# The loop for left-over edges, moved between the third and the fourth chunk of gathered rows

### What is the reference?

```python
h = (x_flat @ W_gat).reshape(M, HEADS, NUM_EXPERTS)
src = jnp.concatenate([edge_index[0], loops])
dst = jnp.concatenate([edge_index[1], loops])
a_src = (h * att_src).sum(-1)
a_dst = (h * att_dst).sum(-1)
e = jax.nn.leaky_relu(a_src[src] + a_dst[dst], negative_slope=0.2)
e_max = jax.ops.segment_max(e, dst, num_segments=M)
ee = jnp.exp(e - e_max[dst])
denom = jax.ops.segment_sum(ee, dst, num_segments=M)
alpha = ee / (denom[dst] + 1e-16)
msg = h[src] * alpha[:, :, None]
agg = jax.ops.segment_sum(msg, dst, num_segments=M).reshape(M, HEADS * NUM_EXPERTS) + b_gat
...
topk_s, topk_i = jax.lax.top_k(scores, TOP_K)
```

### What was edited?

On GpSimd, the 56 gathers move ahead of the loop for left-over edges, which now follows them. On ScalarE and VectorE the loop becomes a function that is called in front of the last of the four chunks. The body of the loop is the same. On all three engines the read of `nleft_i` into a register and the branch move with it.

```diff
 # GpSimd
+            g.wait_ge(s["tab_out"], 16)
+            g.wait_ge(s["idx_ready"], 1)
+            for w in range(W):
+                g.indirect_dma_start(out=nb[:, w, :], ...)
             g.sem_inc(s["pause_step"], 1)
             g.wait_ge(s["left_known"], 1)
             rounds = g.value_load(nleft_i[0:1, 0:1], min_val=0, max_val=EPP)
             with g.If(rounds > 0):
                 ...
-            g.wait_ge(s["tab_out"], 16)
-            g.wait_ge(s["idx_ready"], 1)
-            for w in range(W):
-                g.indirect_dma_start(out=nb[:, w, :], ...)
             g.wait_ge(s["gate_ready"], 1)
 # ScalarE
-            rounds = act.value_load(nleft_i[0:1, 0:1], min_val=0, max_val=EPP)
-            with act.If(rounds > 0):
-                ...
+            def left_weights():
+                rounds = act.value_load(nleft_i[0:1, 0:1], min_val=0, max_val=EPP)
+                with act.If(rounds > 0):
+                    ...
             for n in range(EARLY, MIDDLE):
                 hidden(n)
             for c in range(WCH):
-
+                if c == WCH - 1:
+                    left_weights()
                 act.wait_ge(s["e_in"], c + 2)
 # VectorE
-            rounds = v.value_load(nleft_i[0:1, 0:1], min_val=0, max_val=EPP)
-            with v.If(rounds > 0):
-                ...
+            def left_over():
+                rounds = v.value_load(nleft_i[0:1, 0:1], min_val=0, max_val=EPP)
+                with v.If(rounds > 0):
+                    ...
             for c in range(WCH):
-
+                if c == WCH - 1:
+                    left_over()
                 ww, wc = slice(W_AT[c], W_AT[c + 1]), W_AT[c + 1] - W_AT[c]
```

More of the change, by code:

```diff
@@ L525, in _ @@
                     own_b(4 * blk + 4, blk + 1)
+            g.wait_ge(s["tab_out"], 16)
+            g.wait_ge(s["idx_ready"], 1)
+            for w in range(W):
+                g.indirect_dma_start(out=nb[:, w, :], out_offset=None, in_=tab_d,
+                                     in_offset=bass.IndirectOffsetOnAxis(ap=src_idx[:, w:w + 1], axis=0)).then_inc(s[f"nb_in{sum(w >= x for x in W_AT[1:])}"], 16)
             g.sem_inc(s["pause_step"], 1)
@@ L549, in _ @@
                         g.wait_ge(s["left_in"], n * 16 + 16)
-            g.wait_ge(s["tab_out"], 16)
-            g.wait_ge(s["idx_ready"], 1)
-            for w in range(W):
-                g.indirect_dma_start(out=nb[:, w, :], out_offset=None, in_=tab_d,
-                                     in_offset=bass.IndirectOffsetOnAxis(ap=src_idx[:, w:w + 1], axis=0)).then_inc(s[f"nb_in{sum(w >= x for x in W_AT[1:])}"], 16)
             g.wait_ge(s["gate_ready"], 1)
@@ L1096, in _ @@
             f(g2[:], g2[:], ACT.Exp).then_inc(s["exp_ready"], 1)
-            rounds = act.value_load(nleft_i[0:1, 0:1], min_val=0, max_val=EPP)
-            with act.If(rounds > 0):
[L1100 to L1105, removed]
+            def left_weights():
+                rounds = act.value_load(nleft_i[0:1, 0:1], min_val=0, max_val=EPP)
+                with act.If(rounds > 0):
+                    with act.Fori(0, rounds) as r:
+                        with act.Fori(0, 8 * (P // LW)) as c:
+                            n = r * (8 * (P // LW)) + c
+                            act.wait_ge(s["left_e"], n + 1)
+                            f(g1[:], g1[:], ACT.Exp).then_inc(s["left_exp"], 1)
+                            f(left_w, left_w, ACT.Exp).then_inc(s["left_exp"], 1)
             for n in range(EARLY, MIDDLE):
@@ L1580, in left_edges @@
                 assert done[0] == LEFT_COLUMN, done[0]
-            rounds = v.value_load(nleft_i[0:1, 0:1], min_val=0, max_val=EPP)
-            with v.If(rounds > 0):
[L1585 to L1595, removed]
+            def left_over():
+                rounds = v.value_load(nleft_i[0:1, 0:1], min_val=0, max_val=EPP)
+                with v.If(rounds > 0):
+                    with v.Fori(0, rounds) as r:
+                        ls = s["left_step"]
+                        v.max(out=m8[:], in_=keys[:]).then_inc(ls, 1)
+                        v.wait_ge(ls, r * LEFT_ROUND + 1)
+                        v.memset(pause[:, 1:2], 0.0).then_inc(ls, 1)
+                        v.match_replace(out=keys[:], in_to_replace=m8[:], in_values=keys[:], imm_value=0.0).then_inc(ls, 1)
+                        v.wait_ge(ls, r * LEFT_ROUND + 3)
+                        v.memset(pause[:, 1:2], 0.0).then_inc(ls, 1)
+                        with v.Fori(0, 8) as c:
+                            at = r * LEFT_ROUND + c * LEFT_COLUMN + 4
+                            left_edges(r * 8 + c, c, at)
             for c in range(WCH):
+                if c == WCH - 1:
+                    left_over()
                 ww, wc = slice(W_AT[c], W_AT[c + 1]), W_AT[c + 1] - W_AT[c]
```

### What does the profiler show before the change?

One profiled execution on the slowest core, in us unless ns is written; L12 is line 12 of the kernel. 1 busy time (PEld: TensorE's weight loads), 2 busy tenths in 40 slices (PEclk: granted clock), 3 DMA queues, 4 the chain that ended last, 5 costly groups with the idle time before them and its releaser, 6 DMA issues.

```text
span 691.8 us, 11185 instructions
## 1 busy us (share of the span) xinstructions
PE 530.0 (77%) x4093; PEld 340.1 (49%) x4093; DVE 590.7 (85%) x1225; ACT 322.1 (47%) x382; POOL 323.9 (47%) x198
## 2 busy tenths in 40 slices
PE   2758999999999994977777888888888978953200
PEld 2248798788898992522322333333333564642200
DVE  4999999889789859998688999889989657399997
ACT  2440413522213125788678687767777504323320
POOL 5034033022021000245678789779978707777104
PEclk9669999999999997995899999999999985555555
DMA  8300000000000001000000000000000000113000
GB/s 224 87 8 3 0 3 2 2 11 1 2 10 1 2 9 42 1 0 0 0 0 0 1 0 0 0 1 0 0 0 0 2 9 8 9 7 8 3 0 30
DMA packets 17696, 8.52 MB, mean 12 GB/s; under 512 B 14674, under 2 KB 16882, under 8 KB 17394
## 3 DMA queue, kind: packets, MB, share of 16 engines
q1 hardware_dynamic: 15858, 7.32, 3.9%
q0 software_dynamic: 1792, 0.58, 2.1%
HBM read 6.64 MB, written 1.25 MB: 11 GB/s over the span
## 4 chain that ended last, share of the span: by engine, by line
PE 46%; DVE 26%; issue 11%; ACT 9%; POOL 7%; DMA 1%; ACTq 0%; POOLq 0%; DVEq 0%; SPq 0%
PE ps L634 10%; PE ps L626 9%; POOL arena L516 6%; PE ps L787 5%; PE ps L653 3%; DVE arena L1432 3%; PE ps L610 3%; DVE arena L1619 2%; DVE ps L1422 2%; DVE g L1621 2%; PE ps L877 2%; ACT arena L950 2%; ACT arena L1046 2%; PE ps L890 1%; DVE arena L1267 1%
## 5 line engine op out<-in xcount | busy, mean ns | idle before, releaser
L516 POOL TENSOR_TENSOR arena<-arena 128x1024 f32<-128x1024 f32 x64 | 150.1, 2356 | 38.9 <-PE ps L787 15.2
L1432 DVE TENSOR_TENSOR_SCAN arena<-arena,ps 128x1024 f32<-128x1024 f32 x64 | 144.6, 2280 | 15.5 <-ACT arena L1046 11.3
L787 PE MATMUL ps<-arena,ident 128*128 128x512 f32 x256 | 123.5, 610 | 16.0 <-POOL arena L516 15.6
L481 POOL TENSOR_TENSOR arena<-arena 128x1280 f32<-128x1280 f32 x16 | 39.7, 2501 | 167.4 <-DVE arena L1282 142.1
L787 PEld LDWEIGHTS ps<-arena,ident 128*128 128x128 f32 x256 | 47.2, 192 | 69.2 <-issue 37.6
L1053 ACT ACTIVATE arena<-ps 128x1024 f32<-128x1024 f32 x64 | 65.1, 1017 | 30.8 <-POOL arena L516 23.5
L950 ACT ACTIVATE arena<-ps 128x768 f32<-128x768 f32 x48 | 37.4, 809 | 90.1 <-PE ps L653 90.1
L554 POOL DMA_INDIRECT arena<-node_rows,src_idx x56 | 56.0, 1000 | 37.0 <-DMA node_rows<-hrow 20.3
L1046 ACT ACTIVATE arena<-arena,neg_a 128x1020 f32<-128x1020 f32 x64 | 72.9, 1139 | 0.6 <-DVE arena L1414 0.4
L634 PE MATMUL ps<-arena 128*32 128x64 bf16 x2048 | 69.8, 319 | 2.6 <-DVE arena L1267 2.6
L634 PEld LDWEIGHTS ps<-arena 128*32 128x32 bf16 x2048 | 67.7, 145 | 5.4 <-DVE arena L1267 3.1
(11 more groups left out here) (329 smaller groups left out, 820.7 us busy)
## 6 DMA issues: line engine op xcount, KB each, us to landing
arena<-dram_edges SPq DMA_DIRECT2D x2, 1024.0 KB, 7.3
arena<-dram_x SPq DMA_DIRECT2D x2, 512.0 KB, 4.8
arena<-node_rows,src_idx POOLq DMA_INDIRECT x56, 2.7
x_tok<-dram_x SPq DMA_DIRECT2D x1, 512.0 KB, 9.7
res_scratch<-x_tok SPq DMA_DIRECT2D x4, 128.0 KB, 2.0
arena<-res_scratch SPq DMA_DIRECT2D x1, 512.0 KB, 3.4
w<-dram_w SPq DMA_DIRECT2D x3, 128.0 KB, 2.7
out<-arena SPq DMA_DIRECT2D x1, 352.0 KB, 2.2
```

The source lines that it names most:

```text
L516: g.tensor_tensor(gg[r % 2], hh[r % 2], cs[r % 2], ALU.mult).then_inc(s["g_ready"], 1)
L787: m = pe.matmul(ps[:, 4 + q, :], ident[:], gg[e][:, 512 * q:512 * q + 512], start=False, stop=True, skip_group_check=True)
L1432: v.tensor_tensor_scan(o, x0, x1, 0.0, ALU.mult, ALU.add).then_inc(s["scan_ready"], 1)
```

### How fast was the old version?

| | us |
|---|---|
| median of 3 runs | 696.15 |
| lowest, highest | 692.78, 696.17 |
| the profiled execution's own time | 693.85 |
| its span in the trace | 691.8 |
| VectorE busy | 590.7 (85%) |
| TensorE busy | 530.0 (77%) |
| ScalarE busy | 322.1 (47%) |
| GpSimd busy | 323.9 (47%) |

### Faster or slower?

The kernel needs nearly the same time, 0.38% more.

| | before | after |
|---|---|---|
| median of 42 runs, us | 693.63 | 696.73 |
| lowest run, us | 691.58 | 695.39 |
| ratio of the means to before, 95% interval; without two runs of before, at 767.55 and 1576.14 us | | 1.0038 (1.0024 to 1.0053) |
| the profiled execution, its span, us | 693.85, 691.8 | 697.89, 695.9 |
| VectorE busy, us | 590.7 | 590.7 |

The change makes the kernel slower by 0.38% by the ratio, and by 0.45% by the medians. Both kernels' runs lie on several levels some 3.5 to 4 us apart, for a reason that no run here shows (before near 692.8, 696.3 and 700.5, after near 696.6 and 700.3), and of before a larger share lies on a raised one; so the medians differ by 3.1 us while the lowest runs differ by 3.8 us and the spans by 4.1 us.

A forecast was written before the change was run, and what follows sets the result against it. The prediction took VectorE to bound the kernel where the change acts. Nothing gained at the old place, nothing lost on GpSimd and ScalarE, 2 us on VectorE: 696.15 + 2 = about 698.0 us, range 694.5 to 701.0.

The forecast's parts named there:

- The old place gave nothing: Before the first chunk: load and branch hidden in idle time on all three engines, so moving them away gains 0 us.
- the way to a faster kernel that the prediction named: GpSimd's gathers, no longer behind a branch, bring the first chunk in sooner; about 694 us.
- The new place costs nothing on GpSimd and ScalarE: Before the fourth chunk: load and branch fall into idle time, 34.17 us on GpSimd and 11.98 us on ScalarE; 0 us.
- The price on VectorE: Before the fourth chunk, with no idle time: load, branch and any instruction fetching lie fully on the path; estimated 2 us.
- a bound of 6.20 us on VectorE: Upper limit for VectorE's load, branch and fetching, from its idle stretch at the old place that a gather ended.
- ScalarE's bound: At most about 2.3 us for ScalarE's shorter body, from its 2.34 us idle stretch at the old place, ended by TensorE.
- a fetch would lie on the path: On VectorE before the fourth chunk: whatever instruction fetching the jump needs, counted within the 2 us.
- The sum: Whole kernel: 0 + 0 + 2 us on top of 696.15, given as about 698.0 us.
- the base: The time of the kernel before, 696.15 us, to which the forecast added its terms.
- a loss within half a per cent: Whole kernel: the case of a time within 0.5% of the kernel before; chance 0.71.
- a loss beyond it: Whole kernel: slower by over 0.5%, which needs a jump of over 3.5 us; chance 0.23.

### Why was the prediction right in its direction and short in one term?

**Main cause.** The kernel got slower because VectorE, which bounds this stage, now stands 4.09 us between the third and the fourth chunk: 0.92 us of loading the round count into a register, 0.07 us of branch, and 3.07 us behind the branch, in which a packet of instructions arrives: a fetch of the code behind the unused loop body. With VectorE's part alone put back at its old place the kernel took 693.30 us against 693.12 for the one before, and VectorE did not stand still in front of the fourth chunk. With the unused body cut to four operations at the new place the stay was 1.18 us, no packet of instructions lay in it, and the kernel took 693.98 us.

**The old place gave nothing: right.** The prediction took all three engines' load and branch to be hidden there: on VectorE in 6.20 us of waiting for a gather, with 8.63 us of waiting for ScalarE behind it, on ScalarE in 2.34 us, on GpSimd in 20.29 us. After the change VectorE, ScalarE and GpSimd are still released there by the gather, by TensorE and by the write of the table, and the first chunk's work behind ScalarE begins 0.13 us later, not earlier. The earlier gather (590.87 against 591.54 us) was absorbed by a longer wait for ScalarE, so the way to a faster kernel that the prediction named did not come about.

**The new place costs nothing on GpSimd and ScalarE: right.** Both are idle there for 38.20 and 16.03 us, and with both parts moved and VectorE's alone put back the ratio to the kernel before was 0.9998.

**The price on VectorE: mis-sized.** The prediction put it at 2 us, between a bound of 6.20 us on VectorE and one of about 2.3 us for ScalarE's shorter body. It measured 4.09 us. The mechanism was right and the size was not: the step that failed is taking ScalarE's bound, of a shorter body, as a guide for VectorE. The price is not one of load and branch alone, which together took 0.99 us. With a quarter of the body it was 1.18 us, with a half 1.54 us, with the whole 4.09 us, and only in the last did an instruction packet lie within the stay. The prediction did say that a fetch would lie on the path, but gave it no size of its own. The trace of before had its sign: two packets on an instruction queue (q14) in the very stretch where VectorE waited for the gather. The Trainium skill, in "Runtime: NRT & Kernel Launch", section "Instruction fetch mechanics", says that instructions are prefetched in sequence only, and that a taken branch to a target outside the pages at hand waits for a transfer. The trace agrees, with a packet at 652.4 to 652.55 us inside the 3.07 us. That the cheap jumps over a shorter body are cheap because their target was already at hand fits the traces, but was not tried apart from the length.

**The sum.** It came to about 698.0 us (696.15 + 2 is 698.15) against 696.73 measured, nearer than its term, because a second error went the other way: the base was 696.15 us, a median of three runs, where 42 runs gave 693.63. With that base and the measured stay the sum is 693.63 + 4.09 = 697.7 us; the medians differ by 3.1 us, the lowest runs by 3.8 us and the spans by 4.1 us. That the total came so close is luck, two errors that cancel. So is part of the case it fell into: the prediction held a loss within half a per cent the likeliest, and a loss beyond it to need a jump of over 3.5 us. The jump was 4.09 us, which is 0.59% of 693.63 and shows as that in the spans; only the spread of the runs, which is not the same for both kernels, brings the ratio down to 1.0038.

### What carries over to other kernels?

A branch at run time over a long body that is seldom run is not free: on the engine that bounds the stage, the register load and the jump together cost 3.7 to 6.7 us here, and 1.2 us with a short body. Put it where that engine waits for something else anyway, as the kernel before did, or keep the body short; an early load of the register alone took off 1.2 us of 4.09. To find such a price before moving it, look in the DMA view for instruction packets in the idle stretch where it now hides. A packet alone is no stay: the second one of the changed kernel came while VectorE already worked.

### What did the runs show of the hardware that was not expected?

The price of jumping over code that never runs depended on how much of it there was, and not in proportion: 0.15 us behind the branch for four operations and for a quarter of the body, 0.51 us for a half, 3.07 us for the whole. Whether length as such counts, or where the jump's target lies, is open.

With the branch placed a second time, in front of the third chunk, VectorE stood 5.29 us behind that first one, while gathers took 55% of the DMA engines' time, against 2.92 us behind the second. Two instruction packets lay in the longer stay and one in the shorter; which of the two differences made it longer was not tried.

The load of one number into a register on VectorE took 0.92 us in itself in the changed kernel, and 1.27 and 0.65 us at the two places of the kernel with two branches. The branch took 0.06 to 0.07 us. The Trainium skill, in "Advanced Engine Details and Errata", section "Control Flow Timing", gives about 108 ns for a compare-and-branch. The traces here show some two thirds of that, and the measurement decides.
